# Head projections of the next batch, in halves of two token tiles

### What is the reference?

```python
q = (src @ Wq + bq).reshape(B, T, N_HEAD, HEAD_DIM)
k = (src @ Wk + bk).reshape(B, T, N_HEAD, HEAD_DIM)
v = (src @ Wv + bv).reshape(B, T, N_HEAD, HEAD_DIM)
scores = jnp.einsum('bqhd,bkhd->bhqk', q, k) * scale
probs = jax.nn.softmax(scores, axis=-1)
attn = jnp.einsum('bhqk,bkhd->bqhd', probs, v).reshape(B, T, D_MODEL)
attn = attn @ Wo + bo
x = _layer_norm(src + attn, ln1_g, ln1_b)
```

### Which lines change?

The projections of queries, keys and values become two units each, of two token tiles and half a bank. Transposes of the input move from step 1 to step 0 of the first group; the query halves stand in steps 2 and 3 (the whole was in 3), the key halves in 4 and 6 (the whole was in 4), and the value halves in steps 1 and 4 of the third group (the whole was in step 0 of the second). Each half is copied out by ScalarE on its own.

```diff
+        def two_tiles(ap, k):
+            return ap[:, :].rearrange("p (g t c) -> p g t c", g=G, t=T)[:, :, 2 * k:2 * k + 2, :]
...
-                if u == 4 - LEAD:
-                    at.append(("V", 0, 0))
+                if u in (4 - LEAD, 5 - LEAD):
+                    at.append(("V", 0, u + LEAD - 4))
...
-                ahead = {(0, 1): "xT", (0, 3): "Q", (0, 4): "K", (1, 0): "V"}
+                ahead = {(0, 0): ("xT", 0), (0, 2): ("Q", 0), (0, 3): ("Q", 1), (0, 4): ("K", 0), (0, 6): ("K", 1),
+                         (2, 1): ("V", 0), (2, 4): ("V", 1)}
                 if (g, i) in ahead:
-                    at.append((ahead[g, i], b + 1, 0))
+                    at.append((ahead[g, i][0], b + 1, ahead[g, i][1]))
...
-                        pe.wait_ge(s["t_free"], T_NO["V", n // G, 0] + 1)
+                        pe.wait_ge(s["t_free"], T_NO["V", n // G, 1] + 1)
...
-                    for t in range(T):
-                        ins = nc.tensor.matmul(by_group(x, t), xnT[:, t * P:(t + 1) * P],
+                    to = x[:, 0:PAIR].rearrange("p (g t c) -> p g t c", g=G, t=2)
+                    for a in range(2):
+                        t = 2 * k + a
+                        ins = nc.tensor.matmul(to[:, :, a, :], xnT[:, t * P:(t + 1) * P],
                                                W("qh" if kind == "Q" else "kh"), start=True, stop=True)
...
-                    for t in range(T):
-                        ins = nc.tensor.matmul(x[:, t * D:(t + 1) * D], turned_rows[:, t * P:(t + 1) * P], W("vh"),
+                    for a in range(2):
+                        t = 2 * k + a
+                        ins = nc.tensor.matmul(x[:, a * D:(a + 1) * D], turned_rows[:, t * P:(t + 1) * P], W("vh"),
                                                start=True, stop=True)
...
-                    ins = nc.scalar.copy(qT[:, :], x)
+                    ins = nc.scalar.copy(two_tiles(qT, k), x[:, 0:PAIR].rearrange("p (g t c) -> p g t c", g=G, t=2))
...
-                    dst = vh[:, b % 2, VPAD:].rearrange("p (a e) -> p a e", e=32)
-                    ins = nc.scalar.copy(dst[:, :, 0:DH], x.rearrange("p (a e) -> p a e", e=DH))
+                    dst = vh[:, b % 2, VPAD:].rearrange("p (a e) -> p a e", e=32)[:, 2 * NH * k:2 * NH * (k + 1), 0:DH]
+                    ins = nc.scalar.copy(dst, x[:, 0:PAIR].rearrange("p (a e) -> p a e", e=DH))
...
-                        p.wait_ge(s["t_free"], T_NO[name.upper(), b, 0] + 1)
+                        p.wait_ge(s["t_free"], T_NO[name.upper(), b, 1] + 1)
```

More of the change, by code:

```diff
@@ L1032, in do @@
                         act.wait_ge(s["k_split"], b)
-                    ins = nc.scalar.copy(kT[:, :], x)
+                    ins = nc.scalar.copy(two_tiles(kT, k), x[:, 0:PAIR].rearrange("p (g t c) -> p g t c", g=G, t=2))
                 elif kind == "V":
```

### What did one profiled run look like?

One profiled execution on the slowest core, in us unless ns is written; L12 is line 12 of the kernel. 1 busy time (PEld: TensorE's weight loads), 2 busy tenths in 40 slices (PEclk: granted clock), 3 DMA queues, 4 the chain that ended last, 5 costly groups with the idle time before them and its releaser, 6 DMA issues.

```text
span 847.1 us, 15729 instructions
## 1 busy us (share of the span) xinstructions
PE 700.4 (83%) x5688; PEld 421.2 (50%) x5688; DVE 580.6 (69%) x1330; ACT 490.2 (58%) x1070; POOL 393.9 (47%) x423
## 2 busy tenths in 40 slices
PE   2999987299829999689999989998999888099980
PEld 1567666189817777433434333333333233078880
DVE  2467777333326764789898989998999992437772
ACT  0454453033206556269888878888898886046650
POOL 5265676800077756240434338351834242217774
PEclk9999999599959999869999999999999998579995
DMA  4899000147511002022213013110403111257850
GB/s 163 339 418 375 13 13 26 46 130 234 147 38 25 17 6 51 1 51 32 58 16 61 14 38 89 38 39 14 113 14 58 33 44 33 91 155 235 238 162 21
DMA packets 82013, 78.11 MB, mean 92 GB/s; under 512 B 54789, under 2 KB 72190, under 8 KB 79376
## 3 DMA queue, kind: packets, MB, share of 16 engines
q1 hardware_dynamic: 76992, 66.22, 26.9%
q0 software_dynamic: 4800, 9.82, 3.6%
q10 hardware_dynamic: 144, 1.06, 0.4%
HBM read 33.95 MB, written 31.68 MB: 77 GB/s over the span
## 4 chain that ended last, share of the span: by engine, by line
PE 46%; DVE 25%; issue 11%; ACT 7%; POOL 6%; DMA 3%; POOLq 0%; SPq 0%; ACTq 0%; DVEq 0%
DVE qrows L1070 16%; PE psum L936 7%; PE psum L365 6%; PE psum L388 6%; ACT shared L1023 5%; PE psum L922 4%; PE psum L756 3%; PE psum L768 3%; POOL out L1496 3%; PE psum L375 3%; PE psum L320 2%; PE psum L352 1%; PE psum L959 1%; PE psum L911 1%; PE psum L964 1%
## 5 line engine op out<-in xcount | busy, mean ns | idle before, releaser
L1070 DVE TENSOR_REDUCE qrows<-psum 128x2 f16<-128x1024 f32 x256 | 297.0, 1221 | 22.6 <-PE psum L911 21.3
L1023 ACT ACTIVATE shared<-psum 128x512 f32<-128x512 f32 x512 | 268.7, 602 | 52.9 <-PE psum L922 49.3
L936 PE MATMUL psum<-shared,vh 128*32 128x256 f32 x2048 | 162.2, 396 | 0.0
L922 PE MATMUL psum<-qs,ks 32*128 32x512 f16 x512 | 141.9, 390 | 3.5 <-ACT shared L1023 3.4
L911 PE MATMUL psum<-ks,qs 32*128 32x512 f16 x512 | 101.7, 398 | 11.9 <-DVE qrows L1070 11.3
L922 PEld LDWEIGHTS psum<-qs,ks 32*128 32x128 f16 x512 | 40.7, 91 | 113.0 <-ACT shared L1023 75.4
L472 ACT ACTIVATE pr<-psum,nmax 128x512 f32<-128x512 f32 x64 | 44.0, 687 | 78.4 <-DVE nmax L571 77.2
L388 PEld LDWEIGHTS psum<-vv,pr 128*128 128x128 f32 x512 | 64.4, 192 | 16.3 <-issue 14.4
L1241 POOL TENSOR_TENSOR qT<-qT,r_all 128x512 f32<-128x512 f32 x7 | 8.9, 1274 | 131.0 <-ACT qT L1029 131.0
L388 PE MATMUL psum<-vv,pr 128*128 128x128 f32 x512 | 69.0, 278 | 0.0
L936 PEld LDWEIGHTS psum<-shared,vh 128*32 128x32 f32 x2048 | 42.8, 109 | 52.3 <-issue 36.5
(11 more groups left out here) (224 smaller groups left out, 1262.9 us busy)
## 6 DMA issues: line engine op xcount, KB each, us to landing
shared<-experts SPq DMA_DIRECT2D x35, 578.0 KB, 4.6
slots<-rg SPq DMA_DIRECT2D x17, 1040.0 KB, 27.3
rg<-slots SPq DMA_DIRECT2D x19, 260.0 KB, 3.2
x_rows<-x SPq DMA_DIRECT2D x8, 256.0 KB, 2.9
slots<-rg SPq DMA_DIRECT2D x2, 1024.0 KB, 6.4
rg<-slots SPq DMA_DIRECT2D x16, 128.0 KB, 2.5
expert_rows<-yo SPq DMA_DIRECT2D x16, 128.0 KB, 4.2
w_all<-weights ACTq DMA_DIRECT2D x1, 1034.0 KB, 5.5
```

The costliest lines, as they stand in the source:

```text
L922: nc.tensor.matmul(x, ks[rows, n // G % 2, n % G, c, :], qs2[rows, n % 2, :], start=True, stop=True).then_inc(s["t_full"], 1)
L936: ins = nc.tensor.matmul(MIX[32 * j:32 * j + 32, part], vh[:, n // G % 2, at:at + 32], ptm[:, m % 4, j, part], start=(n % 2 == 0 and c == ...
L1023: ins = nc.scalar.activation(ptm[:, m % 4, k % 4, :], x, ACT.Exp, scale=SCALE_H)
L1070: return nc.vector.tensor_reduce(qrows[:, n // G % 2, n % G, t, 32 * j + 24:32 * j + 57:32], pair, AX, ALU.max, negate=True)
```

### What were the times without the change?

| | before |
|---|---|
| median of three runs | 847.69 us |
| profiled execution | 848.89 us, span 847.1 us |
| TensorE matmul busy | 700.4 us (83%) |
| VectorE busy | 580.6 us (69%) |
| ScalarE busy | 490.2 us (58%) |
| GpSimd busy | 393.9 us (47%) |
| row maxima, VectorE, line 1070 | x256, 297.0 us, 1221 ns each, idle before 22.6 us |
| Exp, ScalarE, line 1023 | x512, 268.7 us, 602 ns each, idle before 52.9 us |

### Did it help?

Change in run time: +0.32%.

The kernel became slower: 850.04 us against 847.43 us, medians of twelve runs each, a ratio of 1.0032 (95% interval 1.0017 to 1.0047). On another chip the changed kernel again and the kernel before gave 851.53 us against 847.83 us, 1.0053 (1.0033 to 1.0073). The profiled execution of the first set took 848.08 us, less than most of its kernel's runs, with a span of 846.2 us; so spans are not compared here, but the stage that was changed.

The account below looks back on a forecast made before the run. VectorE was taken to set the pace, held back by long TensorE units. Gains of 1.5 us less charges of 0.7 us gave 0.8 us in each of seven batches, 5.6 us: 842.1 us, between 837.5 and 848.0 us.

Parts of the forecast that it names:

- VectorE sets the pace: In a 44 us stretch, one batch long, VectorE is busy 40.87 us, ScalarE 38.55 us; long TensorE units hold back its scores.
- 0.5 us for six copies: On ScalarE: two copies of 0.38 us replace one of 0.59 us per product, 0.17 us more each, 0.5 us a batch.
- the value product's gap in the second group: VectorE's 0.68 us idle after the step with the value product should go, as that product leaves the second group.
- What the value halves cost in the third group: Second half beside a double mix: 0.58 us plus copies exceed one score step's lead by some tenths; 0.7 us charged including copies.
- the smaller key and query units save 0.8 us a batch: First group: the stall after the key step falls from 1.72 to about 1.1 us, gaining 0.6 us; the step before, perhaps 0.2 us.
- The counter-case: Third group: ScalarE becomes the pace, VectorE loses 1.8 us a batch against 1.5 us won, about 850 us; slower given 0.11.

### Why was the prediction wrong?

The main cause: the value halves were moved into a place where VectorE had no gap, and there they made one of 1.07 us in each batch. The second half, 0.71 us on TensorE, stands in the step that holds the double mix of 1.07 us. The first half, three steps earlier, makes a product in that same step wait for ScalarE, so that it starts 0.69 us after the score instead of 0.05 us. With the value product whole again in its old step the kernel took 847.58 us, a ratio of 1.0001 to the kernel before (0.9987 to 1.0015), where the change has 1.0032 and 1.0053. With queries and keys whole again and the value halves kept, it stayed slow: 1.0055. Part of the measured loss is not the gap itself but drops of TensorE's clock, as told below.

The prediction said 5.6 us faster, 0.8 us in each of seven batches. In the traces a batch went from 43.18 us to 43.53 us, 0.35 us longer; this and all batch times here are of a batch into which no drop of the clock and no assignment of tokens to experts falls. With the value halves alone it was 0.44 us longer, with the query and key halves alone 0.20 us. Term by term:

- It held that VectorE sets the pace and loses its time to long units on TensorE. TensorE did end 24.5 of the 25.2 us that VectorE stood idle before its maxima. But in the stretch of 44 us that the prediction read, TensorE is the busier of the two, 41.79 us against 40.87 us, and the prediction gave the splitting no cost there. In a batch TensorE's busy time went from 41.06 us to 41.58 us, all of it with the query and key halves (41.57 us with these alone, 41.06 us with the value halves alone), while ScalarE, which was charged 0.5 us for six copies, went from 37.73 us to 37.68 us. The rows are one batch of the kernel before, of the change, with the query and key halves alone and with the value halves alone (length, then busy time of TensorE, its weight loads, VectorE, ScalarE, GpSimd):

```profile
413.62:456.80 43.18, 41.06 (x433) 16.19 (x433) 40.20 (x46) 37.73 (x81) 17.51 (x18) 1.00 0.24 39
```

```profile
412.45:455.98 43.53, 41.58 (x433) 16.37 (x433) 40.26 (x46) 37.68 (x84) 17.57 (x18) 1.00 0.23 38
```

```profile
411.54:454.92 43.38, 41.57 (x433) 16.35 (x434) 40.41 (x46) 37.83 (x83) 17.54 (x18) 1.00 0.25 38
```

```profile
412.81:456.43 43.62, 41.06 (x433) 16.32 (x434) 40.16 (x47) 37.47 (x82) 17.51 (x18) 1.00 0.21 38
```

- That the value product's gap in the second group goes was right and undersized. Forecast 0.68 us; the five maxima there went from 6.90 us (461.65 to 468.55) to 5.85 us, 1.05 us, since the maxima after the gap had also been held back a little, 5.00 us for four. The first of the five in the kernel before:

```profile
461.65 1.22 DVE L1070 TENSOR_REDUCE qrows<-psum 128x2 f16<-128x1024 f32 x1
```

- What the value halves cost in the third group was the step that failed most. The prediction charged 0.7 us in all for that and for ScalarE's six copies, 0.2 us of it for this place. The fifteen maxima went from 17.03 us to 18.21 us, 1.18 us. The reason given, that the half exceeds the lead of one score by some tenths, counted the second half and not what the first half does to the same step. With the first half moved out of the third group the gap fell from 1.07 us to 0.43 us, by 0.64 us; with the second half moved two steps on it fell to 0.26 us, by 0.81 us, though 0.41 us came back two steps later; with half of the second product left out it fell by 0.22 us, by what the product lost (0.71 us to 0.49 us). So neither the collision with the double mix nor the wait for ScalarE alone makes the gap. The two savings add up to more than the gap, so they aren't separate shares of it.
- That the smaller key and query units save 0.8 us a batch was the other failed step. The rest of the batch, 0.35 + 1.05 - 1.18 = 0.22 us, went the other way, and with only these halves in place the batch grew by 0.20 us. A unit of half the product is not half the cost: it takes 0.71 us, not 1.16 / 2 = 0.58 us. The transposes of the input moved one step ahead together with these halves, and no run moved them alone, so what they add to the 0.20 us isn't shown. The rows show the score products at the begin of steps 2 to 5 of the first group, of the kernel before and of the changed one:

```profile
450.74 0.39 PE L911 MATMUL psum<-ks,qs 32*128 32x512 f16 x2
...
451.64 0.39 PE L911 MATMUL psum<-ks,qs 32*128 32x512 f16 x2
...
453.39 0.39 PE L911 MATMUL psum<-ks,qs 32*128 32x512 f16 x2
...
456.34 0.39 PE L911 MATMUL psum<-ks,qs 32*128 32x512 f16 x2
```

```profile
449.92 0.39 PE L916 MATMUL psum<-ks,qs 32*128 32x512 f16 x2
...
451.80 0.39 PE L916 MATMUL psum<-ks,qs 32*128 32x512 f16 x2
...
453.07 0.39 PE L916 MATMUL psum<-ks,qs 32*128 32x512 f16 x2
...
455.52 0.39 PE L916 MATMUL psum<-ks,qs 32*128 32x512 f16 x2
```

  Before, the three steps took 0.90, 1.75 and 2.95 us, with a whole query and a whole key unit in them; now 1.88, 1.27 and 2.45 us, with three halves. Both make 5.60 us. What the key step gained, 0.50 us, the query halves took, and the fourth half came on top two steps later, with a gap of 0.20 us.

- The counter-case that the prediction named came out near in time: ScalarE becomes the pace in the third group through the value copies, 1.8 us a batch are lost where 1.5 us are won, and the kernel takes about 850 us. It had the place right, and its net loss of 0.3 us a batch is close to the 0.35 us. But its terms were not: 1.18 us were lost there, and ScalarE's busy time didn't grow. The nearness of the 850 us is in part luck, as about 1 us of the measured time comes with a drop of the clock that it didn't have.

The batches don't make up all of it. The stage grew by 3.6 us: 0.35 us in six to seven batches is 2.1 to 2.5 us, and the rest is one more drop of the granted clock, two in both traces of the change against one in the one trace of the kernel before, at about 1.1 us each. That the extra drop belongs to the change and not to the execution is likely, as both its traces have the two at the same places, but with one trace of the kernel before it isn't shown. Nor is a tie of the drops to the value halves, though the counts lean that way: none in the stage with the value product whole, four with the value halves alone, two of these in the step with the second half.

The clock also stands behind a result that the gaps don't explain. With the second value half two steps later the kernel took 843.60 us and 843.04 us on two chips, 0.9947 and 0.9940 of the kernel before, with a batch that is still 0.20 us longer than before. Of its two traces one had three drops in the stage and one none; both kept 2.4 GHz through the last mixes (2.01 us against 3.58 us in the change). Why this order keeps the clock up there stays open.

### What carries over to other kernels?

Before a unit is moved, look at what the place it goes to has to give: a stretch where the pacing engine ran without a gap has little to spare, and a unit there costs its product and, through its copy, a wait some steps later. Splitting a unit evens out the steps only if the pieces are cheap; here each half took 0.71 us where half of the whole is 0.58 us, and three steps together stayed at 5.60 us. A step that already holds a double portion is a poor place for a piece: moved two steps on, the second half left 0.26 us of the gap of 1.07 us there, though 0.41 us came back later. And before a gain is booked on the engine that seems to set the pace, the busy time of the others in the same row has to be read too.

### What did the runs show of the hardware?

One and the same kernel gives and loses microseconds by TensorE's clock: the two traces of the kernel with the late second half have three drops and none in the stage. In the stage of the heads the granted clock fell from 2.4 GHz to 1.2 GHz for 3 to 4 us at a time, none to six times in a trace. The second trace of the change shows what went before one of them: TensorE stood 1.80 us waiting for VectorE, worked on, and ran at half rate within 3 us:

```profile
580.78 0.19 PE L980 MATMUL psum<-oh,c_all 128*128 128x32 f16 x1 [1.80 <-DVE qrows L1078]
...
582.86 1.08 PE L941 MATMUL psum<-shared,vh 128*32 128x256 f32 x8
```

The single mix that took 0.64 us at full rate takes 1.08 us here. Such a wait is neither enough nor needed. The kernel before waits equally long at three places (1.8 us at most, 5.4 us in all) and has a drop at one of them only; with the value product whole again there are three such waits and no drop. Two of the four drops in the trace with the value halves alone came where TensorE had stood idle for no more than 0.30 us at a time just before.

The Trainium skill, "TensorE: Matmul & The Clock Gate", section "What's actually happening", says that the gate knows two rates only, half and full. The traces agree: in stretches of 2 us the clock is 0.50 or 1.00 but for those in which it changes.

The maxima showed a price of being alone: 1.23 us after a gap, 17.03 / 15 = 1.14 us each in an unbroken run. By these two figures a gap costs VectorE an estimated 0.1 us more than its length. With the query and key halves alone VectorE stood idle no longer than before, but was busy for 40.41 us instead of 40.20 us in a batch that grew by 0.20 us.
